# A graph layer with gathered neighbours: order of the first loads, column offsets, dense row terms and norm groups changed

**Profile.** One profiled execution on the slowest core, in us unless ns is written; L12 is line 12 of the kernel. 1 busy time (PEld: TensorE's weight loads), 2 busy tenths in 40 slices (PEclk: granted clock), 3 DMA queues, 4 the chain that ended last, 5 costly groups with the idle time before them and its releaser, 6 DMA issues.

```text
span 185.0 us, 1819 instructions
## 1 busy us (share of the span) xinstructions
PE 99.1 (54%) x455; PEld 78.1 (42%) x455; DVE 104.1 (56%) x310; ACT 81.7 (44%) x184; POOL 90.3 (49%) x116
## 2 busy tenths in 40 slices
PE   0799790039284002729986679805977230233560
PEld 0785570015183002717985676502664230222540
DVE  7519999962999699566090600045025077585423
ACT  2249764301559802912529730051152943535531
POOL 8899000277787878787457778787820000000000
PEclk9999965555559755755556957955557655555555
DMA  5999951134311212122109322111210001000100
GB/s 162 295 421 414 311 156 58 43 112 92 78 57 43 57 43 56 43 59 58 44 4 253 120 59 57 54 45 43 57 30 2 4 0 57 0 28 0 43 0 22
DMA packets 11214, 16.08 MB, mean 87 GB/s; under 512 B 3284, under 2 KB 8570, under 8 KB 11204
## 3 DMA queue, kind: packets, MB, share of 16 engines
q1 hardware_dynamic: 6468, 8.69, 13.8%
q0 software_dynamic: 2624, 6.13, 12.2%
q10 hardware_dynamic: 2112, 1.15, 2.4%
HBM read 14.55 MB, written 1.41 MB: 86 GB/s over the span
## 4 chain that ended last, share of the span: by engine, by line
DVE 25%; PE 25%; ACT 21%; DMA 18%; issue 7%; POOL 2%; ACTq 1%; SPq 1%; DVEq 1%
DMA d_table<-d_rows 12%; PE aggp L1235 9%; ACT adj_sb L533 3%; DMA xt<-in_x_dram 3%; DMA g<-d_table,top_j 3%; PE aggp L1251 3%; PE aggp L1216 3%; DVE top_j L751 3%; PE small L1189 3%; DVE g L857 3%; ACT g L540 2%; ACT w_split L533 2%; DVE pick L812 2%; ACT scratch L496 2%; DVE stats L921 2%
## 5 line engine op out<-in xcount | busy, mean ns | idle before, releaser
L446 POOL DMA_INDIRECT g<-d_table,top_j x62 | 61.1, 985 | 36.2 <-issue 18.3
L540 ACT ACTIVATE g<-g 128x512 f32<-128x512 f32 (+1 forms) x20 | 11.4, 583 | 47.1 <-DVE g L857 47.1
L1235 PE MATMUL aggp<-w_split,g 128*128 128x64 f32 (+4 forms) x52 | 11.3, 368 | 19.2 <-ACT g L540 19.2
L1235 PE MATMUL aggp<-adj_sb,g 128*128 128x128 f32 (+2 forms) x84 | 17.8, 371 | 7.0 <-ACT g L540 7.0
L1235 PEld LDWEIGHTS aggp<-w_split,g 128*128 128x128 f32 x52 | 11.0, 308 | 19.9 <-ACT g L540 19.7
L1235 PEld LDWEIGHTS aggp<-adj_sb,g 128*128 128x128 f32 x84 | 14.0, 241 | 9.9 <-ACT g L540 7.6
L496 ACT ACTIVATE scratch<-adj_sb 128x1356 bf16<-128x1356 f32 x9 | 12.0, 1334 | 6.0 <-DVE adj_sb L743 6.0
L745 DVE MAX8 pay<-adj_sb 128x8 f32<-128x1356 f32 x9 | 14.2, 1574 | 0.3
L751 DVE FIND_INDEX8 top_j<-pay,adj_sb 128x8 uint32<-128x1356 f32 x9 | 14.1, 1565 | 0.0
L857 DVE TENSOR_TENSOR g<-g,pay 128x512 f32<-128x512 f32 (+1 forms) x17 | 10.6, 638 | 5.6 <-DMA g<-d_table,top_j 5.0
L533 ACT ACTIVATE adj_sb<-ident,pay 128x128 f32<-128x128 f32 x36 | 11.0, 386 | 1.9 <-DVE pay L799 1.9
(11 more groups left out here) (185 smaller groups left out, 241.0 us busy)
## 6 DMA issues: line engine op xcount, KB each, us to landing
adj_sb<-in_adj_dram SPq DMA_DIRECT2D x8, 677.0 KB, 12.6
g<-d_table,top_j POOLq DMA_INDIRECT x62, 2.7
xt<-in_x_dram SPq DMA_DIRECT2D x2, 256.0 KB, 3.7
d_table<-d_rows ACTq DMA_DIRECT2D x2, 256.0 KB, 12.8
adj_sb<-in_adj_dram SPq DMA_DIRECT2D x1, 391.4 KB
out_dram<-y SPq DMA_DIRECT2D x1, 256.0 KB
adj<-in_adj_dram SPq DMA_DIRECT2D x1, 253.5 KB, 21.4
adj<-in_adj_dram SPq DMA_DIRECT2D x1, 246.5 KB, 18.9
```

The costliest lines, as they stand in the source:

```text
L446: pool.indirect_dma_start(g[:, FIRST_SLOT[p] + k, :], None, table, bass.IndirectOffsetOnAxis(ix[:, lo + k:lo + k + 1], 0)).then_inc(g_in[u ...
L540: nc.scalar.activation(gs, gs, ACT.Gelu).then_inc(gelu_done, 1)
L1235: ins = pe.matmul(aggp[:, a:b], g[:, FIRST_SLOT[p] + k, :], w_of(p, k)[:, a - lo:b - lo], start=False, stop=(k == COUNT[p] - 1), skip_grou ...
```

**Old kernel.**

| what | value |
|---|---|
| median of 3 runs | 186.04 us (184.74 to 187.03) |
| the profiled execution's own time | 186.83 us |
| its span in the profile | 185.0 us |
| granted clock of TensorE, mean | 0.641 of full speed |
| busy: TensorE matmul | 99.1 us (54%) |
| busy: VectorE | 104.1 us (56%) |
| busy: ScalarE | 81.7 us (44%) |
| busy: GpSimd | 90.3 us (49%) |
| indirect gathers from the table of d | 62 for lists, 10 for packs |

**Task.**

```python
s = x @ msg_w[:, :D].T
d = x @ msg_w[:, D:].T
messages = gelu(s[:, None, :] + d[None, :, :] + msg_b)
aggregated = einsum('ijd,ij->id', messages, adj)
new_feats = concatenate([x, aggregated]) @ upd_w.T + upd_b
h = gelu(new_feats) + x
y = layernorm(h) * ln_w + ln_b
out = layernorm(x + y)            # this one without weights
```

**Change tried.** SyncE waits for the last full load of x before the loads of adj, and for the store of d before the fourth wide load. The columns at which the parts of a split list begin are written by index patterns (iota) into one row and brought to the partitions by eight matmuls, where GpSimd computed steps and VectorE reduced them. For the dense row, the ids of its 32 candidates are spread to all partitions by one matmul with a diagonal, where eleven matmuls did it, and the row's own s term is computed ahead of the loop; twelve pieces of gathers, not eleven, come before those of the dense row. Tiles 1 to 10 are normed as one group, tile 0 as a second. The calls of `slots`, `weights`, `signs`, `adds` and `pack_rows` stand in another order.

```diff
-    BEFORE_DENSE = WIDE + 2
+    BEFORE_DENSE = WIDE + 3
+    BEFORE_TABLE = 3
...
-    SUMMED = [WIDE + 1, WIDE + 1, HALF + 2, len(PIECES)]
+    SUMMED = [HALF + 2, HALF + 2, HALF + 2, len(PIECES)]
+    NORMS = [(1, TILES, 3), (0, 1, 5)]
...
+            sp.wait_ge(x_in[BANKS - 1], 16)
             for v in range(WIDE):
+                if v == BEFORE_TABLE:
+                    sp.wait_ge(table_out, 16 * BANKS)
...
-            for e, r in enumerate(SIZES):
-                ins = pool.iota(edges[:, e, :], [[r, MAX_M]], base=0, channel_multiplier=0,
-                                allow_small_or_imprecise_dtypes=True)
...
+            pool.memset(base_row[:, :, :], 0.0).then_inc(base_cleared, 1)
+            pool.wait_ge(base_cleared, 1)
             for v in range(WIDE, V):
-                for n, (first, m, w) in enumerate(STEPS[v]):
...
-                        ins = pool.tensor_scalar(step_up[:, v - WIDE, a:last], edges[:, e, a:last], ids[:, 0:1], float(w),
-                                                 ALU.is_lt, ALU.mult)
+                col = 0
+                for first, m, w in STEPS[v]:
+                    ins = pool.iota(base_row[0:1, v - WIDE, first * R[v]:(first + m) * R[v]
+                                             ].rearrange("p (b r) -> p b r", r=R[v]), [[w, m], [0, R[v]]],
+                                    base=col, channel_multiplier=0, allow_small_or_imprecise_dtypes=True)
+                    col += m * w
+            ins.then_inc(base_in, 1)
...
             act.wait_ge(table_out, 16 * BANKS)
-            slots(11, 12)
             sums(0)
             sums(1)
-            weights(WIDE + 4, WIDE + 6)
+            sums(2)
             update(0)
-            slots(12, 13)
             update(1)
-            weights(WIDE + 6, len(PIECES))
-            sums(2)
+            update(2)
             slots(13, 14)
             act.preload_act_table(ACT.Sqrt)
-            root(0)
-            root(1)
+            root(0, 0)
+            weights(WIDE + 6, len(PIECES))
+            root(0, 1)
             act.preload_act_table(ACT.Gelu)
-            update(2)
-            slots(14, 15)
-            act.preload_act_table(ACT.Sqrt)
-            root(2)
-            root(3)
...
+            slots(14, len(PIECES))
             sums(3)
             update(3)
             act.preload_act_table(ACT.Sqrt)
-            root(6)
-            root(7)
+            root(1, 0)
+            root(1, 1)
...
             def prepare_ids(c):
                 v.wait_ge(ids_ps, c + 1)
+                v.tensor_scalar(id_diag[:, :], ident[0:CHUNK, 0:CHUNK], small[0:CHUNK, 40:41], None, ALU.mult
+                                ).then_inc(diag_ready, 1)
...
-            v.wait_ge(steps_in, SPLIT + 2)
-            v.tensor_reduce(base[:, :], step_up[:, :, :], AX.X, ALU.add).then_inc(base_ready, 1)
-            v.wait_ge(base_ready, 1)
             largest(0)
...
             scan(3)
+            adds(0, 1)
             scan(4)
             scan(5)
+            adds(1, 2)
             scan(6)
+            v.wait_ge(node_ps, 1)
+            v.tensor_copy(pay[:, WIDE:V, IDCOL], small[:, 0:SPLIT])
+            v.tensor_copy(base[:, :], small[:, SPLIT:2 * SPLIT]).then_inc(node_ready, 1)
             flag_mids(0)
-            adds(0, 1)
...
             centre(0)
+            centre(1)
             adds(13, 14)
+            centre(2)
+            scaled(0)
+            adds(14, 15)
             norms(0)
-            centre(1)
-            adds(14, 15)
+            adds(15, 16)
+            normed(0)
+            adds(16, len(PIECES))
+            centre(3)
+            scaled(1)
             norms(1)
-            adds(15, 16)
-            centre(2)
-            adds(16, 17)
-            norms(2)
-            adds(17, len(PIECES))
-            centre(3)
-            norms(3)
+            normed(1)
...
-                for t in range(TILES):
-                    ins = pe.matmul(small[:, 3 * P:3 * P + CHUNK], ids[:, t:t + 1].broadcast_to([P, P]), pick_row[:, t, :],
-                                    start=(t == 0), stop=(t == TILES - 1))
                 ins.then_inc(ids_ps, 1)
+
+            def spread_ids(c):
+                pe.wait_ge(diag_ready, c * 2 + 2)
+                pe.matmul(small[:, 3 * P:3 * P + CHUNK], ones_row[:, :], id_diag[:, :], start=True, stop=True
+                          ).then_inc(spread_ids_ps, 1)
...
+            prepare(0)
+            slots(5, 6)
+            spread_ids(0)
             new_start(2)
-            prepare(0)
-            slots(4, 5)
+            slots(6, 7)
             pack_rows(2)
-            slots(5, 9)
+            slots(7, 8)
             self_slots()
-            slots(9, 11)
+            row_terms(0)
+            slots(8, 11)
             heavy_rows()
             new_start(3)
-            slots(11, 12)
+            slots(11, 13)
             new_end(0)
-            slots(12, 13)
             new_end(1)
             new_end(2)
             slots(13, len(PIECES))
```

More of the change, by code:

```diff
@@ L83, in layer @@
     PARTS_OF = {R[v]: M[v] for v in range(WIDE, V)}
-    MAX_M = max(M)
     STEPS = [[(sum(m for m, _ in spans[:n]), m, w) for n, (m, w) in enumerate(spans)] for spans in SPANS]
@@ L145, in layer @@
         ones32 = sb("ones32", [P, TILES], F32)
-        ones_row = sb("ones_row", [1, P], F32)
+        ones_row = sb("ones_row", [CHUNK, P], F32)
         zerob = sb("zerob", [1, BANK], BF16)
@@ L149, in layer @@
         fold_pad = sb("fold_pad", [P, len(SIZES), 2 * P + max(SIZES)], BF16)
-        step_up = sb("step_up", [P, SPLIT, MAX_M], F32)
         base = sb("base", [P, SPLIT], F32)
@@ L153, in layer @@
         repeatb = sb("repeatb", [P, SPLIT, P], BF16)
-        edges = sb("edges", [P, len(SIZES), MAX_M], F32)
         top_j = sb("top_j", [P, V * SLOTS], U32)
@@ L171, in layer @@
         w_pack = sb("w_pack", [P, sum((LAST - PK[c]) * (PACKS[c][3] - PACKS[c][2]) for c in (1, 2))], F32)
+        base_row = w_pack[0:1, 0:SPLIT * P].rearrange("p (v n) -> p v n", n=P)
         flat = adj_sb[:, :, :].rearrange("p t n -> p (t n)")
@@ L204, in layer @@
         sTh = sb("sTh", [P, CHUNK], F32)
+        id_diag = sb("id_diag", [CHUNK, CHUNK], F32)
         ix_all = sb("ix_all", [P, CHUNK + 2], I32)
@@ L256, in layer @@
         masks = sem("masks")
-        steps_in = sem("steps_in")
+        base_cleared = sem("base_cleared")
+        base_in = sem("base_in")
         nodes_in = sem("nodes_in")
@@ L309, in layer @@
         ids_ps = sem("ids_ps")
+        diag_ready = sem("diag_ready")
+        spread_ids_ps = sem("spread_ids_ps")
         sTh_ps = sem("sTh_ps")
@@ L376, in _ @@
             n_out = 0
-            for k, (a, b) in enumerate(GROUPS):
+            for k, (a, b, _) in enumerate(NORMS):
                 sp.wait_ge(out_ready, k + 1)
                 f = min(b, FULL)
[L380 to L383, removed]
+                sp.dma_start(out[a * P:f * P, :].rearrange("(t p) d -> p t d", p=P),
+                             y[:, a:f, :]).then_inc(stored, 16)
+                n_out += 1
                 if b > FULL:
@@ L402, in _ @@
             pool.wait_ge(adj1_pad, 2)
-            for e, r in enumerate(SIZES):
-                ins = pool.iota(edges[:, e, :], [[r, MAX_M]], base=0, channel_multiplier=0,
-                                allow_small_or_imprecise_dtypes=True)
[L406 to L409, removed]
-            for v in range(WIDE, V):
-                for n, (first, m, w) in enumerate(STEPS[v]):
-                    last = first + m + (n < len(STEPS[v]) - 1)
-                    a, e = first + 1, SIZES.index(R[v])
-                    if last > a:
-                        ins = pool.tensor_scalar(step_up[:, v - WIDE, a:last], edges[:, e, a:last], ids[:, 0:1], float(w),
-                                                 ALU.is_lt, ALU.mult)
-                ins.then_inc(steps_in, 1)
+            pool.memset(base_row[:, :, :], 0.0).then_inc(base_cleared, 1)
+            pool.wait_ge(base_cleared, 1)
+            for v in range(WIDE, V):
+                col = 0
[5 more added lines that the diff above has]
+            ins.then_inc(base_in, 1)
             pool.memset(fold_pad[:, :, :], 0.0).then_inc(fold_padded, 1)
@@ L583, in update, with root @@
                                      ACT.Gelu).then_inc(act_done, 1)
-            def root(n):
-                a, b = GROUPS[n // 2]
-                act.wait_ge(var_ready, n + 1)
+            def root(j, n):
+                a, b, first = NORMS[j]
+                act.wait_ge(var_ready, first + n)
                 nc.scalar.activation(sd[:, a:b], mv[:, a:b, 1], ACT.Sqrt, bias=eps[:, 0:1]).then_inc(sd_ready, 1)
             s_copy(0)
-            signs(0, 1)
+            signs(0, 2)
             s_copy(1)
-            signs(1, 2)
+            signs(2, 3)
             dT_copy()
-            signs(2, 3)
             s_copy(2)
@@ L600, in _ @@
             s_copy(4)
+            slots(0, 1)
             signs(5, REST)
-            slots(0, 1)
```

(127 more changed lines are left out.)

9 lines of the change are left out of this document (removed).

**Estimate beforehand.** The prediction took the kernel to be bound, where the change acts first, by the chain ending in the gathers. Its terms, 5 + 1 + 4 + 3 + 6 = 19 us off 186.04, gave about 167 us, range 158 to 177 us.

**Outcome.** Run time went down by 15.6%.

The changed kernel took 156.93 us (median of 4 runs, 156.36 to 160.06), the kernel before 185.57 us beside it (4 runs): a ratio of 0.844, with a 95% interval of 0.836 to 0.852. The profiled execution took 156.36 us, with a span of 154.5 us. The forecast was 167 us, with 158 to 177 us as the range; the time lies 1.1 us under it.

A forecast was written before the change was run, and what follows sets the result against it.

The forecast's parts named there:

- The early store of d: Before the scans: store of d lands near 17 us sooner, gathers start 17 to 18 us sooner; about 5 us gained.
- The steps by index patterns: Before the scans: VectorE's 5.52 us wait for GpSimd's steps gives perhaps 1 us, as the first wide load lands late.
- 4 us for the small matmuls: Before the dense row: 4.84 us of small matmuls leave the chain for one matmul; 4 us taken.
- 3 us for the list matmuls: Before the dense row's own short terms: 5.98 us of list matmuls can run earlier, their gathers being in sooner; 3 us taken.
- The tail: At the end: three rounds of centring and norms become one over ten tiles, saving table loads and engine hops; 6 us.
- the reordered queues: ScalarE and TensorE: more gain if their reordered queues follow the earlier gathers closely, less if they limit next; no size given.
- The cost that it named: In the tail: the single group must wait for all its sums, which costs some of the 6 us.
- The strongest way to the other side: Fourth wide load arrives too late for the scans, later loads follow late, the ten-tile group delays the end; 188 us.

**Why the prediction was right in direction and too small.**

The forecast was a sum of five terms, 19 us; 28.6 us came. Two terms were sized far too small, and with them the time fell under the range. The main cause of the 28.6 us is that work of three engines was laid side by side where it stood in a row, in two places. Putting the norms back into groups costs 11.8 us (168.73 against 156.93 us), where 6 us were forecast for the tail. Putting the dense row's own terms back behind the list matmuls, and its ids back to eleven matmuls, costs 10.9 us (167.81 us; 8.8 us from fastest run to fastest run), where 7 us were forecast. The third part, SyncE's two waits that let the store of d go early, costs 11.0 us when it alone is taken away (167.88 us), where 5 us were forecast. These three add to more than the 28.6 us, because the change moves VectorE's first adds to a place that is dear without the early store; by stages of the two traces, the part up to the dense row gave 4.55 us, the dense row 10.9 and the tail 15.1.

**The early store of d: 5 us, by VectorE's own wait for the first gather.** The stage up to the marking of the dense row's candidates gave 4.55 us, with 6 forecast for it and for the steps together, so the sum held by luck, but not the mechanism. With the store's waits alone in the kernel before, the first gather started 15.6 us sooner and the time did not move (ratio 0.998, interval 0.991 to 1.005): VectorE's wait for the gather, 4.99 us, turned into one of 4.27 us for a wide load, and GpSimd idled 18.12 us further on. In the changed kernel the wait of 4.99 us became 3.54 and 0.37 us, and the largest part of the stage's gain, 3.5 us, is less waiting of VectorE for ScalarE's sums. Taking the waits away there costs 11 us, since two adds now stand early among the scans and VectorE stands still for 15.78 us at the first. The early store pays for itself only as the condition of that order; without it the order makes the stage 6.8 us longer than before. What VectorE's early adds give by themselves was read from traces and not run alone. The step that failed was to take a wait away from the chain and not ask which transfer the new order of loads would delay.

**The steps by index patterns: about 1 us.** Right in size, 0.66 us, and only partly for the reason given. The wide load did land at about 10 us, and the scan began 3.4 us sooner; but 2.7 us of that went back in a multiply that took 3.52 us and not 0.81. GpSimd was adding two tensors from SBUF at that time (three instructions, 11.71 to 15.14 us). The Trainium skill, "SBUF — State Buffer", section "Who interferes with whom", says that a VectorE instruction with two inputs in SBUF contends with a GpSimd instruction that reads SBUF, and that the shared port is an exclusive lock. The trace agrees: the multiply ends at 15.29 us, 0.15 us after GpSimd's adds, while the search with a single tensor as its large input took 1.57 us beside them in the kernel before. How long VectorE is held is not settled by it: in the kernel before the same multiply also ran beside these adds (14.54 to 18.06 us) and took 0.81 us, ending 0.15 us behind the first of the three. Why it got in there after one and here only after all three stays open.

**The dense row's stage: 4 us for the small matmuls and 3 us for the list matmuls.** This term was mis-sized; the stage gave 10.9 us, and almost all of it, 10.8 us, is there when the row's gelu starts. The prediction took half of the 5.98 us of list matmuls that stood in front of the row's terms; all of it went (with the terms put back, 6.24 us stand there again). It took 4 us of the 4.84 us of small matmuls for the ids; putting these back costs only about 1.2 us. Another 2.7 us came from an edit that had no term, the ids' matmuls put ahead of 3.15 us of update matmuls, and 1.0 us from 22 matmuls that took 4.04 us and not 5.03.

What the list matmuls did once they were out of the way had no term either: they filled 6.6 us in which TensorE stood idle. Before, the granted clock fell from 0.89 (the list matmuls) to 0.50 behind that idle stretch, which is the lower level of 1.2 GHz, and the row's six matmuls took 5.03 us; now it stays at 1.00, 2.4 GHz, and they take 2.60. The Trainium skill, "TensorE: Matmul & The Clock Gate", section "What's actually happening", says that the array's clock has these two levels and falls when the engine has been idle; by that rule the matmuls behind a filled gap take about half the time. Four of the five traces with the gap filled agree (2.60 us). In the fifth, the norms in groups with the last weights late, the clock fell to 0.50 during the six matmuls, which took 3.71 us, though TensorE had been busy before them; idleness alone does not explain that, and it stays open. In the changed kernel the time gained here went to 14 list matmuls ahead of the first update, where 8 stood, so it shows in the tail.

**The tail: 6 us for the table loads and the hops between ScalarE and VectorE.** This is the largest miss; the tail gave 15.1 us. With four groups it takes 43.4 us, with ten tiles as one group 33.1. The prediction counted table loads of 1.28 us: four fewer of them, 5.1 us. What counts is VectorE's idle time in a round, into which the load, the root, a list gelu and the way there and back all fall: 2.2 to 2.8 us before each first reciprocal and 0.43 us before each second, 8.95 us in all against 0.21 us with ten tiles at once. A further 4.8 us came from list matmuls moved ahead of the first update; of the first reciprocal's wait of 7.64 us before, 2.84 were left. The prediction had no term for them, though it named the reordered queues as a way to more. Where ScalarE's last weights stand made no difference that can be told (ratios 0.909 and 0.912). The cost that it named, that the single group holds things back, is there: 8.49 us of list matmuls now stand behind the norms. It is small, since the way from the last norm of the group to the copy of the last sums grew only from about 6.1 to 7.3 us.

The strongest way to the other side, a late fourth wide load, did occur as a mechanism, with a later one of the nine: VectorE waited 4.27 us for a wide load with the store's waits alone, and 0.37 us in the changed kernel, where it had already waited 3.54 us for the first gather shortly before.

**What to carry to other kernels.**

When a wait on the critical engine is taken away, look for the next transfer or engine that this engine needs: a queue that started 16 us sooner was worth nothing while its next meeting point was reached at the same time, and the same two waits were worth 11 us once the order of work used them. In a tail of norms that pass between two engines, price a round by the idle time of the busier engine, not by the instruction that causes it, and give that engine the other tiles meanwhile. Short matmuls on which a long chain of other engines depends go ahead of bulk matmuls; the bulk then fills TensorE's gap, and in four of five traces the clock stayed at its upper level. When several edits are judged one at a time, compare their sum with the whole: here it was larger, because one edit was the condition of another.

**What the runs showed of the hardware.**

- A store of 192 KB beside nine wide loads of adj took 21.9 to 22.3 us to land in three traces, and 3.4 to 5.8 us in five traces in which only three such loads had been issued ahead.
- The six matmuls of the dense row took 5.03 us in three traces (the kernel before, the same with the store's waits alone, and the changed kernel with the dense row's terms put back; TensorE idle for some 6.6 us before them in each), at a granted clock of 0.50. With list matmuls in that gap they took 2.60 us in four traces and 3.71 us in a fifth.
- A change of ScalarE's table cost 1.28 us, and the root behind it started at once (table load 126.62 to 127.90, root at 127.92 us).
- A VectorE multiply of 128x128 with both inputs in SBUF, 0.27 to 0.32 us when GpSimd added nothing, took 3.52 us beside three adds of GpSimd in a row. In five more traces of the new order it started between 10.72 and 12.24 us and ended at 15.3 us each time. In the kernel before, and in the same with the store's waits alone, it took 0.81 us beside the same adds.
